# Attention of the last quad in feature form, with a turn back through TensorE, and a moved transfer

## The chip, the cores and the metric

One Trainium2 chip; the kernel runs on all 8 NeuronCores of it, each on 16 of the 128 graphs. A core has five engines with their own instruction streams: TensorE (PE in the profile), VectorE (DVE), ScalarE (ACT), GpSimd (POOL) and SyncE (SP), which here only issues DMA transfers. They meet at semaphores. The metric is the device time of the slowest core in microseconds (us).

## The reference

Two layers of masked attention over 128 graphs of 128 nodes and 512 features, 8 heads of 64, each with a residual and a layer norm:

```
def layer(x, adj, W, b, out_projection):
    q, k, v = (x @ W[n] + b[n] for n in "qkv")          # split into 8 heads of 64
    scores = einsum('bqhd,bkhd->bhqk', q, k) / 8 + mask  # mask: -1e9 where adj is 0
    attn = softmax(scores)
    out = einsum('bhqk,bkhd->bqhd', attn, v)             # back to 512 features
    return out @ Wo + bo if out_projection else out
x = layernorm(x + layer0(x))      # with Wo
x = layernorm(x + layer1(x))      # without
```

## The kernel before

A core works on quads of four graphs: `G` = 4 quads per layer, so steps 0 to 3 are layer 0 and steps 4 to 7 layer 1; `LAST` is 7, and `b` counts the graphs 0 to 3 of a quad. A step does keys, queries and values of its quad as split float32r products on TensorE, the scores, then the attention of the quad before. VectorE masks the scores, ScalarE takes the exponentials, GpSimd divides by the row sums (`normalise_probs`), VectorE transposes the probabilities in 32x32 blocks (`turn_blocks`), and four DMA transfers from SP's queue move the blocks to their place (`turn_probs`, into `prob_t`). Every order is written by hand: each engine's program is a list of calls, and an engine runs its list strictly in that order, so a call that waits holds back all that stands behind it.

Attention of layer 1 comes in two forms. In feature form (`attend`), the values are the stationary operand: eight matmuls with 128 moving columns leave the 512 features on partitions. To reach tokens again, VectorE transposes blocks (`turn_attention`), and four DMA transfers carry them into place (`carry_attention`, into `att_lo`) before the residual sum. In token form (`attend_tokens`, `head_tokens`), the probabilities are the stationary operand: sixteen matmuls with 64 moving columns leave tokens on partitions, and the residual sum reads the bank of PSUM directly. Before, the four graphs of the last quad use token form (`by_tokens`); graph 3 is done in two halves (`last_values`, `last_attention`). The form also sets the layout in which `turn_blocks` writes (`by_head`).

The last step (`last_step` on TensorE and ScalarE, the part under `s == LAST` on SP, `end_of_program` on VectorE, the lines behind the loop on GpSimd) finishes quads 6 and 7 together. `a` is quad 6 there. Quad 6 is attended in feature form, its four carries are split over the queues of SP (graphs 0 and 1) and of ScalarE (2 and 3), and its residual sums lie with GpSimd (`residual1`). For quad 7 VectorE does the sums (`residual_tokens`) and the statistics; GpSimd takes the power and the shift; ScalarE applies both (`normalise_rows`), except for graph 3, which VectorE normalises at the very end. `values_out` copies a graph's values from PSUM to SBUF on ScalarE, and attention waits for that copy (`v_set`) and for the probabilities (`prob_t_in`).

Of the kernel before, what the change touches and what calls it, by code (L numbers as in the profile page):

```python
# [23 lines left out]
ALU = mybir.AluOpType  # L24
ACT = mybir.ActivationFunctionType

P = 128
NODES = 128
D = 512
H = 8  # L30
HD = D // H
NC = D // P
QB = 4
# [14 lines left out]
def adj_resnorm_kernel(nc, x_tok, x_feat, adj, wts, biases, out):  # L48
# [3 lines left out]
    with ExitStack() as ctx:  # L52
# [38 lines left out]
        x1_turned_pair = sb("x1_turned", [P, 2, D])  # L91
        x1_turned = [x1_turned_pair[:, i, :] for i in range(2)]

        turned_last = sb("turned_last", [P, 2 * D])

        mask = [sb(f"mask{l}", [P, NODES]) for l in range(2)]
# [93 lines left out]
        shift_set = sem("shift_set")  # L190
        ln_set = sem("ln_set")
        last_ln_set = sem("last_ln_set")

        x1_turned_set = sem("x1_turned_set")
        x1_bias_set = sem("x1_bias_set")
# [67 lines left out]
        def by_tokens(a, b):  # L263


            return a == LAST

        def blocks_before(a, b):

# [54 lines left out]
        def _(sp):  # L324
# [67 lines left out]
            def step(s):  # L392
# [29 lines left out]
                if s == LAST:  # L422
                    carry_attention(sp, a, 0)
                    turn_probs(LAST, 0)
                    carry_attention(sp, a, 1)
                    turn_probs(LAST, 1)
                    turn_probs(LAST, 2)
                    turn_probs(LAST, 3)
                    for q in range(a, LAST + 1):
                        for b in range(QB):  # L430
                            store_y(sp, q, b)
                    return
# [49 lines left out]
        def _(pe):  # L482
# [104 lines left out]
                    last = head_tokens(HALF_ATTENTION[i], LAST, QB - 1, h)  # L587
                last.then_inc(att_done, 1)

            def attend_tokens(a, b):  # L590

                pe.wait_ge(prob_t_in[b], 64 * (a + 1))
                pe.wait_ge(v_set, QB * a + b + 1)
                for h in range(H):
                    last = head_tokens(att_bank(a, b), a, b, h)
                last.then_inc(att_done, 1)

            def step(s):
                a = s - 1
# [70 lines left out]
            def last_step():  # L670
                a = LAST - 1
                masked = 2 * QB * LAST
                pe.wait_ge(x_hi_set, X_BEFORE + QB * LAST + QB)
                pe.wait_ge(x_lo_set, X_BEFORE + QB * LAST + QB)
                for m in range(NC):

                    pe.wait_ge(masked_set, masked - 4 + m + 1)
                    keys(LAST, m)
                for m in range(NC):

                    pe.wait_ge(at1_blocks_set, QB * (a - 1 - G) + m + 1)
                    queries(LAST, m)
                pe.wait_ge(k_set, NC * (LAST + 1))
                values(a, 1)
                pe.wait_ge(q_set, NC * (LAST + 1))
                scores(LAST, 0)
                scores(LAST, 1)
                scores(LAST, 2)
                pe.wait_ge(v_set, QB * a + 2)
                scores(LAST, 3)  # L690


                pe.wait_ge(masked_set, masked + 3)
                attend(a, 0)
                pe.wait_ge(masked_set, masked + 4)
                attend(a, 1)
                values(a, 2)
                values(a, 3)
                pe.wait_ge(masked_set, masked + 5)
                attend(a, 2)  # L700
                pe.wait_ge(masked_set, masked + 6)
                attend(a, 3)
                pe.wait_ge(masked_set, masked + 7)
                values(LAST, 0)
                pe.wait_ge(masked_set, masked + 8)
                values(LAST, 1)
                attend_tokens(LAST, 0)
                values(LAST, 2)
                attend_tokens(LAST, 1)
                attend_tokens(LAST, 2)  # L710


                pe.wait_ge(v_set, QB * LAST + 1)
                pe.wait_ge(at1_blocks_set, blocks_before(a, 2) + 1)
                last_values(0)
                last_values(1)
                pe.wait_ge(prob_t_in[QB - 1], 64 * (LAST + 1))
                last_attention(0)
                last_attention(1)
# [11 lines left out]
        def _(act):  # L731
# [36 lines left out]
            def exps(a, b, halves=(0, 1)):  # L768

                for i in halves:  # L770
                    act.wait_ge(masked_set, 2 * (QB * a + b) + i + 1)
                    for n in range(NC):
                        last = act.activation(prob[b][:, i, n, :], prob[b][:, i, n, :], ACT.Exp,  # L773
                                              bias=neg_max[b][:, i, n:n + 1], scale=-1.0,
                                              accum_out=row_sum[b][:, i, n:n + 1])
                    last.then_inc(exp_set, 1)

            def last_values_out(i):
                cols = slice(i * D // 2, (i + 1) * D // 2)
# [62 lines left out]
            def last_step():  # L842
# [12 lines left out]
                exps(LAST, 3)  # L855
                values_out(LAST, 0)
                carry_attention(act, a, 2)
                carry_attention(act, a, 3)
                values_out(LAST, 1)
                normalise_rows(a, 0)  # L860
                values_out(LAST, 2)
                normalise_rows(a, 1)
                normalise_rows(a, 2)
                normalise_rows(a, 3)
                last_values_out(0)
                last_values_out(1)
                for b in range(QB - 1):
                    normalise_rows(LAST, b)
# [7 lines left out]
        def _(dve):  # L876
# [121 lines left out]
                dve.tensor_tensor(total, attention_turned(b), total, ALU.add).then_inc(sum_set, 1)  # L998

            def residual_tokens(a, b):  # L1000
                dve.wait_ge(att_done, QB * a + b + 1)
                dve.wait_ge(last_x_in[b], 16)
                dve.tensor_tensor(res_of(a, b), ring[att_bank(a, b)][:], res_of(a, b), ALU.add).then_inc(sum_set, 1)  # L1003

# [42 lines left out]
            def finish_start(f, b):  # L1047
                if layer_of(f) == 0:
                    residual0(f, b)
                elif by_tokens(f, b):  # L1050
                    residual_tokens(f, b)
                else:
                    residual1(f, b)
# [113 lines left out]
        def _(pool):  # L1167
# [39 lines left out]
            def step(s):  # L1207
# [21 lines left out]
                if s < LAST:  # L1229
                    for b in range(0 if s == 0 else 2, QB):  # L1230
                        x_low(s + 1, b, raw_of(b))
                if s == 0:
                    pool.wait_ge(rows_in, 16 * 2)
                if s == 1:
                    pool.wait_ge(bo_set, 1)
# [5 lines left out]
                normalise_probs(s, 2)  # L1241

            pool.memset(minus_half[:], -0.5).then_inc(consts_set, 1)
            pool.wait_ge(consts_set, 1)
            x_low(0, 0, x_raw[0])
            x_low(0, 2, x_raw[2])
# [66 lines left out]
```

## Time and profile before

| | |
|---|---|
| median of 3 runs | 392.36 us (392.36 to 393.11) |
| profiled execution, device time | 392.23 us |
| its span, slowest core (core 2) | 390.4 us |
| spans of all cores | 387.5 to 390.4 us |
| TensorE busy | 380.3 us (97%) |
| VectorE, ScalarE, GpSimd busy | 247.9, 205.1, 176.1 us |
| mean granted clock of TensorE, core 2 | 0.994 |

The span runs from the first to the last instruction of a core; the device time is 1.83 us longer. Times in the rows below count from the span's start. A busy share is a mean over the whole program; what counts here is the last 30 us, in which the two last quads are finished.

### The profile page before, as it was taken

To read this page: it belongs to the slowest core of one execution; us is meant where nothing else is said; L and a number is where in the kernel's file an instruction comes from. 1 tells how busy PE (TensorE), PEld (TensorE's weight loads), DVE (VectorE), ACT (ScalarE), POOL (GpSimd) and SP (SyncE) were. 2 spreads that over 40 slices of the span, in tenths; PEclk is the share of its full clock that TensorE was granted. 3 is DMA by queue.
4 is the path that set the end of the run, shared out by engine and by line. 5 is a ranking of instruction groups with operands and counts; after the bars stand their busy time and mean duration, and the time that the engine had idled before them with its cause. 6 is when DMAs were issued, how large, how long until landed. Compare 5 with 4: busy or idle time off the path is not lost.

```text
span 390.4 us, 7484 instructions; the slowest of 8 cores (387.5 to 390.4 us)
## 1 busy us (share of the span) xinstructions
PE 380.3 (97%) x2490; PEld 322.2 (83%) x2490; DVE 247.9 (63%) x893; ACT 205.1 (53%) x651; POOL 176.1 (45%) x174
## 2 busy tenths in 40 slices
PE   6999999999999999999999999999999999999993
PEld 6988887888888888889888898888888888888883
DVE  3552944384941949708499666792499529829856
ACT  3654963493232951428944269033484339528533
POOL 1150267243855428616209637464057304513573
PEclk9999999999999999999999999999999999999997
DMA  7999974513468043679433683356627671665684
GB/s 193 269 232 211 172 226 103 173 38 73 125 169 248 1 109 80 187 183 304 101 119 88 181 235 94 79 151 151 214 47 169 178 255 36 144 178 182 153 230 163
DMA packets 55191, 60.94 MB, mean 156 GB/s; under 512 B 6464, under 2 KB 39488, under 8 KB 55104
## 3 DMA queue, kind: packets, MB, share of 16 engines
q1 hardware_dynamic: 51168, 58.62, 56.8%
q10 hardware_dynamic: 3984, 1.84, 2.0%
q8 instruction: 20, 0.33, 0.4%
q14 instruction: 19, 0.16, 0.1%
HBM read 27.93 MB, written 15.73 MB: 112 GB/s over the span
## 4 chain that ended last, share of the span: by engine, by line
PE 83%; DMA 4%; SPq 4%; DVE 3%; ACT 2%; ACTq 2%; issue 1%; POOL 1%; POOLq 0%; DVEq 0%
PE ring L512 38%; PE ring L521 31%; PE ring L548 6%; PE ring L559 6%; PE ring L490 2%; SPq L374 2%; DMA prob_t<-prob_t 2%; ACTq L316 2%; ACT prob L773 2%; DMA x_raw<-x_feat 2%; SPq L316 1%; DVE norm L1009 1%; DVE prob L945 1%; DMA prob_t<-prob 1%; DVE x_raw L1003 1%
## 5 line engine op out<-in xcount | busy, mean ns | idle before, releaser
L1180 POOL TENSOR_TENSOR prob<-prob,inv_sum 128x512 f32<-128x512 f32 x64 | 66.9, 1071 | 98.8 <-DVE inv_sum L953 98.8
L945 DVE CUSTOM_DVE_ANT_0 prob<-ring,mask 128x128 f32<-128x128 f32 x256 | 55.3, 286 | 84.6 <-PE ring L548 84.6
L773 ACT ACTIVATE prob<-prob,neg_max 128x128 f32<-128x128 f32 x256 | 99.0, 394 | 11.3 <-DVE neg_max L945 11.3
L753 ACT ACTIVATE k_full<-ring,bk_col 128x512 f32<-128x512 f32 x32 | 37.2, 1212 | 69.2 <-PE ring L512 65.7
L1170 POOL TENSOR_TENSOR xt_lo<-x_raw,xt_hi 128x512 fp32r<-128x512 f32 x30 | 42.1, 1422 | 26.8 <-DVE xt_hi L903 26.8
L759 ACT ACTIVATE q_full<-ring,bq_col 128x512 f32<-128x512 f32 x32 | 22.1, 690 | 57.8 <-PE ring L512 57.8
L512 PE MATMUL ring<-xt_hi,w_hi_q 128*128 128x512 f32 x128 | 50.2, 392 | 0.0
L512 PE MATMUL ring<-xt_hi,w_lo_q 128*128 128x512 f32 x128 | 49.8, 389 | 0.0
L512 PE MATMUL ring<-xt_lo,w_hi_q 128*128 128x512 f32 x128 | 49.8, 389 | 0.0
L773 ACT ACTIVATION_READ_ACCUMULATOR prob<-prob,neg_max 128x1 f32 x256 | 49.6, 194 | 0.0
L521 PE MATMUL ring<-w_hi_v,xt_hi 128*128 128x512 f32 x124 | 49.3, 398 | 0.0
L521 PE MATMUL ring<-w_hi_v,xt_lo 128*128 128x512 f32 x124 | 48.3, 390 | 0.0
L521 PE MATMUL ring<-w_lo_v,xt_hi 128*128 128x512 f32 x124 | 48.3, 389 | 0.0
L512 PE MATMUL ring<-xt_hi,w_hi_k 128*128 128x512 f32 x120 | 46.8, 390 | 0.0
L512 PE MATMUL ring<-xt_lo,w_hi_k 128*128 128x512 f32 x120 | 46.7, 389 | 0.0
L512 PE MATMUL ring<-xt_hi,w_lo_k 128*128 128x512 f32 x120 | 46.7, 389 | 0.0
L1188 POOL TENSOR_TENSOR norm<-norm,minus_half 128x1 f32<-128x1 f32 x32 | 18.2, 569 | 53.1 <-DVE norm L1015 51.4
L548 PEld LDWEIGHTS ring<-k_full,q_full 64*128 64x128 f32 x512 | 29.2, 188 | 2.8 <-issue 2.8
L548 PE MATMUL ring<-k_full,q_full 64*128 64x128 f32 x512 | 30.7, 275 | 0.0
L1175 POOL TENSOR_TENSOR x_res<-x_res,bo_row 128x512 f32<-128x512 f32 x16 | 20.0, 1279 | 22.3 <-DMA x_res<-x_tok 22.3
L512 PEld LDWEIGHTS ring<-xt_hi,w_hi_q 128*128 128x128 f32 x128 | 24.0, 188 | 5.2 <-issue 0.2
L512 PEld LDWEIGHTS ring<-xt_lo,w_hi_q 128*128 128x128 f32 x128 | 24.0, 188 | 5.2 <-issue 0.2
(100 smaller groups left out, 687.8 us busy)
## 6 DMA issues: line engine op xcount, KB each, us to landing
x_raw<-x_feat SPq DMA_DIRECT2D x32, 256.0 KB, 5.8
prob_t<-prob SPq DMA_DIRECT2D x64, 128.0 KB, 2.7
prob_t<-prob_t SPq DMA_DIRECT2D x60, 128.0 KB, 2.7
x_res<-x_tok SPq DMA_DIRECT2D x28, 256.0 KB, 4.9
x_feat<-x_turned SPq DMA_DIRECT2D x64, 64.0 KB, 2.1
x_tok<-x_res SPq DMA_DIRECT2D x16, 256.0 KB, 2.4
out<-x_res SPq DMA_DIRECT2D x12, 256.0 KB, 2.9
att_lo<-x_turned SPq DMA_DIRECT2D x24, 64.0 KB, 2.1
```

The costliest lines, as they stand in the source:

```text
L512: last = pe.matmul(ring[bank][:], wp[:, c, cols], xp[:, c, :], start=(c == 0 and n == 0), stop=(c == NC - 1 and n == 2))
L521: last = pe.matmul(ring[bank][:], xp, wp[:, c, :], start=(c == 0 and n == 0), stop=(c == NC - 1 and n == 2))
L548: last = pe.matmul(ring[2 * b + e][:, c * NODES:(c + 1) * NODES], q_full[rows, c, tok], k_full[rows, c, tok], start=True, stop=True)
L559: last = pe.matmul(ring[att_bank(a, b)][e * HD:(e + 1) * HD, c * NODES:(c + 1) * NODES], v_of(a, b)[:, h * HD:(h + 1) * HD], by_head(prob_ ...
L753: act.activation(key_columns(m), key_bank_view(s, m), ACT.Identity, bias=bk_col[layer_of(s)][:, m:m + 1]).then_inc(k_set, 1)
L759: act.activation(q_full[:, m, :], ring[m][:], ACT.Identity, bias=bq_col[layer_of(s)][:, m:m + 1]).then_inc(q_set, 1)
L773: last = act.activation(prob[b][:, i, n, :], prob[b][:, i, n, :], ACT.Exp, bias=neg_max[b][:, i, n:n + 1], scale=-1.0, accum_out=row_sum[b ...
L945: last = dve.tensor_tensor_reduce(prob[b][:, i, n, :], score_bank(b, i)[:, n, :], mask[layer][:], -SCALE, BIG, ALU.add, ALU.min, neg_max[b ...
L1170: pool.tensor_tensor(features(xt_lo[s % 2], b), raw_view(raw), features(xt_hi[s % 2], b).bitcast(F32), ALU.subtract).then_inc(x_lo_set, 1)
L1175: pool.tensor_tensor(x_res[b][:], x_res[b][:], bo_row[:], ALU.add).then_inc(x_res_set, 1)
L1180: pool.tensor_tensor(prob[b][:, i], prob[b][:, i], inv_sum[b][:, i, :].unsqueeze(2).to_broadcast([P, NC, NODES]), ALU.mult).then_inc(norm_ ...
L1188: pool.tensor_tensor(rstd[b], var_eps[b], minus_half[:], ALU.pow).then_inc(rstd_set, 1)
```

## The change

For graphs 0 to 2 of the last quad attention is in feature form too (`by_tokens` now holds for graph 3 alone). ScalarE copies the result from PSUM to SBUF (`attention_out`), and TensorE turns it back to tokens with four 128x128 matmuls in transpose mode against an identity (`turn_back`), into the same bank; VectorE's residual sum waits for that (`att_back`). GpSimd makes the identity at the start and in step 0. On SP the carry of graph 3 of quad 6 now stands behind that of graph 1; it was on ScalarE's queue. ScalarE's list at the end has another order.

```diff
@@ by_tokens
-            return a == LAST
+            return a == LAST and b == QB - 1
@@ SP, step(s), s == LAST
                     carry_attention(sp, a, 0)
                     turn_probs(LAST, 0)
                     carry_attention(sp, a, 1)
+                    carry_attention(sp, a, 3)
                     turn_probs(LAST, 1)
                     turn_probs(LAST, 2)
                     turn_probs(LAST, 3)
@@ TensorE (attend_tokens is removed)
+            def turn_back(b):
+
+                pe.wait_ge(att_out_set, b + 1)
+                if b == 0:
+                    pe.wait_ge(identity_set, 2)
+                for c in range(NC):
+                    last = pe.matmul(ring[att_bank(LAST, b)][:, c * P:(c + 1) * P], att_out[b][:, c * P:(c + 1) * P],
+                                     identity[:], start=True, stop=True, is_transpose=True)
+                last.then_inc(att_back, 1)
@@ TensorE, last_step
                 values(LAST, 1)
-                attend_tokens(LAST, 0)
+                attend(LAST, 0)
                 values(LAST, 2)
-                attend_tokens(LAST, 1)
-                attend_tokens(LAST, 2)
+                turn_back(0)
+                attend(LAST, 1)
+                attend(LAST, 2)
...
                 last_values(0)
+                turn_back(1)
+                turn_back(2)
                 last_values(1)
@@ ScalarE
+            def attention_out(b):
+                act.wait_ge(att_done, QB * LAST + b + 1)
+                act.activation(att_out[b][:], ring[att_bank(LAST, b)][:], ACT.Copy).then_inc(att_out_set, 1)
@@ ScalarE, last_step
                 carry_attention(act, a, 2)
-                carry_attention(act, a, 3)
                 values_out(LAST, 1)
+                attention_out(0)
                 normalise_rows(a, 0)
+                normalise_rows(a, 1)
                 values_out(LAST, 2)
-                normalise_rows(a, 1)
+                attention_out(1)
+                attention_out(2)
+                last_values_out(0)
                 normalise_rows(a, 2)
                 normalise_rows(a, 3)
-                last_values_out(0)
                 last_values_out(1)
@@ VectorE
             def residual_tokens(a, b):
-                dve.wait_ge(att_done, QB * a + b + 1)
+                dve.wait_ge(att_back, b + 1)
@@ GpSimd, step 0, behind x_low
+                    pool.wait_ge(identity_set, 1)
+                    pool.affine_select(out=identity[:], in_=identity[:], pattern=[[-1, P]], base=0, channel_multiplier=1,
+                                       compare_op=ALU.is_equal, fill=0.0).then_inc(identity_set, 1)
@@ GpSimd, start
             pool.memset(minus_half[:], -0.5).then_inc(consts_set, 1)
+            pool.memset(identity[:], 1.0).then_inc(identity_set, 1)
```

Two places in the order of the programs. SP's queue in the last step, up to the first store of quad 6; `att_lo` rows are carries (`bv1_row` holds graph 3), `prob_t1` to `prob_t3` are the probabilities of graphs 1 to 3. Before:

```order
L316 DMA att_lo<-x1_turned 128x1x128 x4
L374 DMA prob_t0<-prob_t1 128x1x256 x4
L316 DMA att_lo<-x1_turned 128x1x128 x4
L374 DMA prob_t1<-turned_last 128x1x256 x4
L374 DMA prob_t2<-prob0 128x1x256 x4
L374 DMA prob_t3<-prob1 128x1x256 x4
L309 DMA out<-x_res0 128x512
```

And now:

```order
L321 DMA att_lo<-x1_turned 128x1x128 x4
L379 DMA prob_t0<-prob_t1 128x1x256 x4
L321 DMA att_lo<-x1_turned 128x1x128 x4
L321 DMA att_lo<-bv1_row 128x1x128 x4
L379 DMA prob_t1<-turned_last 128x1x256 x4
L379 DMA prob_t2<-prob0 128x1x256 x4
L379 DMA prob_t3<-prob1 128x1x256 x4
L314 DMA out<-x_res0 128x512
```

Four issues of the carry of graph 3 stand ahead of the twelve for the probabilities of graphs 1 to 3.

ScalarE's list from the last copy of values of the last quad's graph 0 on; `v_other1` and `v_other2` are values of graphs 1 and 2, `v_other3` the two halves of graph 3, `x_res` rows are `normalise_rows` of quad 6. Before:

```order
L766 ACTIVATE v_first1<-ring6 128x512
L316 DMA att_lo<-bo_row 128x1x128 x4
L316 DMA att_lo<-bv1_row 128x1x128 x4
L766 ACTIVATE v_other1<-ring7 128x512
L787 ACTIVATE x_res0<-x_res0,shift,norm 128x512
L766 ACTIVATE v_other2<-ring1 128x512
L787 ACTIVATE x_res1<-x_res1,shift,norm 128x512
L787 ACTIVATE x_res2<-x_res2,shift,norm 128x512
L787 ACTIVATE x_res3<-x_res3,shift,norm 128x512
L782 ACTIVATE v_other3<-ring6 128x256
L782 ACTIVATE v_other3<-ring2 128x256
```

And now:

```order
L321 DMA att_lo<-bo_row 128x1x128 x4
L777 ACTIVATE v_other1<-ring7 128x512
L791 ACTIVATE att_out0<-ring0 128x512
L802 ACTIVATE x_res0<-x_res0,shift,norm 128x512
L802 ACTIVATE x_res1<-x_res1,shift,norm 128x512
L777 ACTIVATE v_other2<-ring1 128x512
L791 ACTIVATE att_out1<-ring7 128x512
L791 ACTIVATE att_out2<-ring1 128x512
L797 ACTIVATE v_other3<-ring6 128x256
L802 ACTIVATE x_res2<-x_res2,shift,norm 128x512
L802 ACTIVATE x_res3<-x_res3,shift,norm 128x512
L797 ACTIVATE v_other3<-ring2 128x256
```

One group of transfers has left the list, three copies of attention are new in it, and the copy of the values of graph 2 now stands behind the normalisation of quad 6's graph 1.

## Rows read from the trace of the kernel before

**Rows 1.** The profile page's head.

```profile
span 390.4 us, 7484 instructions; the slowest of 8 cores (387.5 to 390.4 us)
```

**Rows 2.** The chain that ended last: start us, us, what.

```profile
377.00 1.29 POOL x_res L1200
```

**Rows 3.** Timeline of ScalarE: start us, us, engine, line, operation, [idle before <-releaser].

```profile
366.99 3.24 ACTq L316 DMA_DIRECT2D att_lo<-bo_row  x4
370.33 4.00 ACTq L316 DMA_DIRECT2D att_lo<-bv_row  x4
374.43 0.60 ACT L766 ACTIVATE v_other<-ring 128x512 f32<-128x512 f32 x1 [6.91 <-issue]
...
376.11 0.81 ACT L787 ACTIVATE x_res<-x_res,shift,norm 128x512 f32<-128x512 f32 x1
```

**Rows 4.** Timeline of TensorE; a float32 matmul leaves two records.

```profile
361.82 2.13 PE L559 MATMUL ring<-prob_t,v_other 128*64 128x128 f32 x32
...
369.54 2.15 PE L569 MATMUL ring<-v_first,prob_t 128*64 128x64 f32 x32
...
375.17 4.06 PE L569 MATMUL ring<-v_other,prob_t 128*64 128x64 f32 x64 [0.52 <-ACT v_other L766]
379.16 0.39 PE L579 MATMUL ring<-w_hi_v,xt_hi 128*128 128x256 f32 x1
...
382.22 2.14 PE L569 MATMUL ring<-v_other,prob_t 128*64 128x64 f32 x32
```

**Rows 5.** Timeline of VectorE.

```profile
378.31 0.69 DVE L1009 BATCH_NORM_STATS2 norm<-x_res 128x6 f32<-128x512 f32 x1 [2.55 <-POOL x_res L1200]
...
379.33 0.69 DVE L1003 TENSOR_TENSOR x_raw<-ring,x_raw 128x512 f32<-128x512 f32 x1
...
384.58 0.42 DVE L1025 TENSOR_TENSOR x_raw<-ring,x_raw 128x256 f32<-128x256 f32 x1
...
385.39 0.41 DVE L1025 TENSOR_TENSOR x_raw<-ring,x_raw 128x256 f32<-128x256 f32 x1
```

**Rows 6.** Lines L579, L490 (7 to 13 us), L626: ns min/median/max, first and last start.

```profile
L579 PE MATMUL ring<-w_lo_v,xt_hi x8: 281/283/283, 379.4 to 381.9; 128*128 128x256 f32 x8
...
L490 PE MATMUL ring<-xt_lo,w_hi_k x8: 415/415/415, 8.8 to 12.0; 128*128 128x256 f32 x8
...
L626 PE MATMUL ring<-x_turned x2: 590/590/591, 58.4 to 58.8; 128*128 128x512 f32 x2
```

**Rows 7.** Line L963, blocks of probabilities: 0 to 350 us, then 355 to 380 us.

```profile
L963 DVE STREAM_TRANSPOSE prob_t<-prob x28: 668/672/715, 49.2 to 330.9; 128x512 f32<-128x512 f32 x28
...
L963 DVE STREAM_TRANSPOSE prob_t<-prob x2: 1130/1130/1130, 360.3 to 361.3; 128x512 f32<-128x512 f32 x2
```

**Rows 8.** Timeline of GpSimd, from the start and in the tail.

```profile
4.61 1.27 POOL L1170 TENSOR_TENSOR xt_lo<-x_raw,xt_hi 128x512 fp32r<-128x512 f32 x1 [3.79 <-DVE xt_hi L903]
...
42.05 2.04 POOL L1180 TENSOR_TENSOR prob<-prob,inv_sum 128x512 f32<-128x512 f32 x2 [12.21 <-DVE inv_sum L953]
...
375.23 0.27 POOL L1193 TENSOR_SCALAR shift<-norm 128x1 f32<-128x1 f32 x1
377.00 1.28 POOL L1200 TENSOR_TENSOR x_res<-att_lo,x_res 128x512 f32<-128x512 f32 x1 [1.50 <-DMA att_lo<-bv_row]
```

**Rows 9.** Timeline of SP's queue: DMA issues of one line together.

```profile
359.84 2.49 SPq L316 DMA_DIRECT2D att_lo<-x_turned  x4
...
370.35 6.72 SPq L374 DMA_DIRECT2D prob_t<-prob  x8
```

**Rows 10.** SP's issues of probabilities, 376.4 to 377.1 us: ns min/median/max.

```profile
L374 SPq DMA_DIRECT2D prob_t<-prob x2: 603/606/609, 375.8 to 376.5; - x2
```

**Rows 11.** DMA issues, 362.4 to 365.0 us: count, KB each, median us to landing.

```profile
prob_t<-prob_t SPq DMA_DIRECT2D x4, 128.0 KB, 2.7
```

**Rows 12.** DMA issues, 370.34 to 373.6 us.

```profile
prob_t<-prob SPq DMA_DIRECT2D x4, 128.0 KB, 3.8
```

**Rows 13.** Busy time by stretch of PE, PEld, DVE, ACT, POOL; clock, DMA share, GB/s.

```profile
369.50:384.40 14.90, 14.35 (x165) 13.08 (x164) 10.37 (x25) 5.93 (x10) 10.16 (x17) 1.00 0.73 206
```

More of the change, by code:

```diff
@@ L92, in adj_resnorm_kernel @@
         x1_turned = [x1_turned_pair[:, i, :] for i in range(2)]
+        att_out = [sb(f"att_out{b}", [P, D]) for b in range(QB - 1)]
+        identity = sb("identity", [P, P])
         turned_last = sb("turned_last", [P, 2 * D])
@@ L192, in adj_resnorm_kernel @@
         last_ln_set = sem("last_ln_set")
+        identity_set = sem("identity_set")
+        att_out_set = sem("att_out_set")
+        att_back = sem("att_back")
         x1_turned_set = sem("x1_turned_set")
@@ L588, in last_attention @@
                 last.then_inc(att_done, 1)
[L590 to L596, printed above, removed]
+            def turn_back(b):
[6 more added lines that the diff above has]
+                last.then_inc(att_back, 1)
             def step(s):
@@ L1049, in finish_start @@
                     residual0(f, b)
-                elif by_tokens(f, b):
+                elif f == LAST:
                     residual_tokens(f, b)
```

## The prediction

> **What bounds the kernel now.** The slowest core's span is 390.4 us [rows 1] and the change touches only its last 20 us, so I read those engine by engine. The chain that ended last does not run through TensorE there: it comes from ScalarE's own DMA issues, then GpSimd's residual sum of graph 3 of quad 6 at 377.00 [rows 2], then VectorE to the end. ScalarE [rows 3] issues two groups of four "carry" transfers, from 366.99 to 374.33, and cannot copy values meanwhile: the copy for graph 1 of the last quad starts at 374.43, though TensorE had finished those values at 369.54, where its next work begins [rows 4]. TensorE idles 0.52 us before 375.17 for it. VectorE waits 2.55 us for GpSimd and has no gap from 378.31 to its last pieces: 1.02 us of statistics, 5.25 us for three graphs (1.75 us each, 379.33 to 384.58), then the two halves of the last graph at 384.58 and 385.39 [rows 5]. TensorE ends at 382.22 + 2.14 = 384.36. So VectorE sets the end, TensorE is one microsecond behind it, and **385.39, the start of VectorE's second half, is the number to follow**: what comes after it (statistics, power, normalisation, store) is the same in both kernels.
>
> **Cheaper attention.** Attention by tokens cost 2.15 us for graph 0 and 4.06 us for graphs 1 and 2. In feature form two graphs cost 2.13 us, 1.07 us each [rows 4]. That is 3.2 us in place of 6.2: 3.0 us less on TensorE.
>
> **The turns back.** Each is four full-array matmuls with 128 moving columns. No row shows one. The nearest has the same stationary size and 256 columns [rows 6]; 24 of those took 379.16 to 382.22, so 0.128 us each, and four make 0.5 us. Below that, the feature-form rows, 1.07 / 8 = 0.13 us per matmul of two passes, give 0.27 us for four single passes. Above, the plain float32 matmul of 512 columns has two records 0.4 us apart [rows 6]; a quarter of the columns in two passes is 0.2 us, so 0.85 us for four. I take 0.5, because that row shares the stationary size; the bounds are 0.3 and 0.85. Three turns make 1.5 us, so TensorE keeps a saving of 1.5 us. *The Trainium skill, "TensorE: Matmul & The Clock Gate", section "Part 4: PE-mode transpose", gives about 275 ns for a 128x128 bf16 transpose inside a kernel; as an estimate that makes 1.1 us per turn, and the sum below would come out 1.0 us later.*
>
> **ScalarE** gains three copies of 128x512, 0.6 us each like its row at 374.43 [rows 3]. The copy for graph 0 lies beside values 2 on TensorE (2.8 us, half of 363.95 to 369.54 [rows 4]), those for graphs 1 and 2 beside the wait for transfers and the first half of the last values (1.53 us): nothing. Without that cover the third would cost 0.6 us.
>
> **The transposes on VectorE.** The feature layout took 0.67 us per half in earlier quads, the token layout 1.13 us here [rows 7]. Six halves save 2.7 us of VectorE before 370, so GpSimd scales graphs 2 and 3 over a microsecond sooner and can begin the residual sums sooner. The third sum still waits for the carry of graph 2, which ScalarE issues as before.
>
> **The moved transfer.** The carry of graph 3 leaves ScalarE, which is free at 366.99 + 3.24 = 370.23, so values 1 are copied near 371. GpSimd waited 1.50 us for this carry before 377.00; now it lands before 373.5, and the sum can follow the shift that ends at 375.5 [rows 8]. VectorE's statistics could then start near 376.9, 1.4 us sooner.
> But SP is a serial queue, already full here. From 359.84 to 370.35 it issued four groups of four, 2.63 us each, without a pause, and went on to 377.07 [rows 9]. The moved group stands ahead of the probabilities of graphs 1, 2 and 3 and takes the slot up to 370.35. Graph 1's now go out from 370.35, graph 2's from 372.98, graph 3's from 375.61. The last of four issues starts 2.49 - 0.61 = 1.88 us into a group [rows 9, 10], for graph 2 at 374.86. On an undisturbed queue it lands 2.7 us after issue [rows 11], at **377.6**; while ScalarE issued beside SP that took 3.8 us [rows 12], but ScalarE issues nothing after 370.23 now. So what is queued behind the moved group is attention of graphs 1 to 3, and TensorE waits for it.
>
> **The sum, by TensorE's new order.** Attention 0 ends near 370.6, values 2 near 373.4, turn 0 near 373.9. Attention 1 waits for its probabilities: last issue 372.23, landing 375.0, end 376.1. Attention 2 needs values 2 copied, and ScalarE now normalises graph 1 of quad 6 first: even with that shift as late as now (375.5), 0.81 us for the normalisation [rows 3] and 0.6 us for the copy end at 376.9. The probabilities at 377.6 come later and decide. Attention 2 ends at 377.65 + 1.07 = 378.7; first half values + 1.53 = 380.25; turn 1 at 380.75; turn 2 at 381.25; second half values at 382.8; last attention + 2.14 = 384.9. VectorE takes graph 1 at 380.8, graph 2 at 382.55, the first half (0.81 us) at 384.3 and the second at **385.1**, just after TensorE's end. Against 385.39 that is 0.3 us sooner: the TensorE time that is saved and the earlier statistics both go into the new wait for SP.
> With turns of 0.3 us the second half starts at 384.9 (0.5 sooner); with 0.85 us TensorE ends at 385.6 and it starts at 385.65 (0.25 later).
> The identity costs GpSimd one fill ahead of 3.79 us of waiting and one selection ahead of 12.21 us of waiting [rows 8]: nothing, and if each took as long as a 128x512 sum (1.3 us) still nothing.
> The profiled execution took 392.23 us, 1.83 more than its span; the median is 392.36. Minus 0.3: 392.1. A measurement of this kernel can tell about 0.2% (0.8 us) from no change.
>
> **Rivals.**
> *A. The turns do not overlap.* If each matmul pays the 0.283 us that a 256-column one lasts [rows 6], a turn takes 1.13 us. TensorE then ends at 386.2, and the second half starts 0.8 us later than now: 393.2, on the border of no change. For it: no row shows this form. Against it: every other stream of matmuls here overlaps. Chance 0.12.
> *B. Slower: SP stays slow.* The eight issues from 370.35 took 6.72 us, 0.84 each where 0.66 is usual, and landed in 3.8 us [rows 9, 12]. If that is the queue's own load and not ScalarE's, two groups cost 1.4 us more and the landing 1.1 us more: graph 2's probabilities come at 380.1 and the second half 2.2 us later than now, 394.6. It decides from a landing at 377.9 (the sign is lost) and passes the bound at 378.7. Against it: the last two of those eight, with ScalarE silent, took 0.6 us each [rows 10]. Chance 0.11.
> *C. The clock falls.* TensorE would stand still for 1.1 and 1.5 us ahead of attentions 1 and 2. It kept full clock from 369.5 to 384.4 [rows 13] with one gap of 0.52 us. At the lower of its two levels (1.2 GHz in place of 2.4) an early 256-column matmul lasted 415 ns against 283 [rows 6]; the 7.2 us of work after 377.6 would grow by 3.4 us at that ratio, by 7.2 if it doubles: 397. Against it: between the gaps TensorE does a turn and an attention. Chance 0.05. *The Trainium skill, "TensorE: Matmul & The Clock Gate", "Part 1: The HAM clock gate", says that idling closes the gate to half rate, and Part 4 that transposes do not count as busy in the same way, which speaks for this rival; the trace of before has no longer gap in its tail to try it on.*
> *D. Faster: SP keeps up.* If graph 2's probabilities land by 376.9, values 2 decide; with turns of 0.3 us the second half starts near 384.2, 1.2 us sooner: 391.2. For it: less traffic is in flight than before. Against it: twelve issues of 0.61 us [rows 10] would each have to be 0.06 us shorter. Chance 0.22.
>
> **How the numbers follow.** The forecast, 392.1, has 0.50. Half of A stays within 0.2%, so "same" has 0.56; "slower" has the other half, B and C, 0.22; "faster" is D, 0.22. The range runs from D to past A and leaves out C and most of B: 391.2 to 393.4.
>
> **What would show it.** Right: SP's issues unbroken from 359.84 to about 378; TensorE waiting twice for a probability transfer, one to two microseconds each; VectorE's graph 1 held by its turn and not by GpSimd; GpSimd's third wait for a carry gone. Wrong: attention 2 right behind attention 1 (then D), turns over 0.85 us (A), SP issues over 0.8 us after 371 (B), attention that takes twice as long (C).

## The result: slower by two thirds of a per cent

| | before | after |
|---|---|---|
| median device time | 392.48 us (4 runs, 392.36 to 393.11) | 395.29 us (4 runs, 395.19 to 395.86) |
| ratio, 95% interval | | 1.0066 (1.0050 to 1.0081) |
| profiled execution, device time | 392.23 us | 395.86 us |
| span, slowest core | 390.4 us, core 2 | 394.1 us, core 6 |
| spans of all cores | 387.5 to 390.4 us | 390.3 to 394.1 us |

The forecast was 392.1 us, the top of its range 393.4 us. The head of the page after, and the engines' busy times:

```profile
span 394.1 us, 7419 instructions; the slowest of 8 cores (390.3 to 394.1 us)
...
PE 380.7 (97%) x2454; PEld 321.7 (82%) x2454; DVE 246.7 (63%) x893; ACT 207.0 (53%) x654; POOL 176.9 (45%) x176
```

TensorE executes fewer instructions than before (2454 against 2490) and yet is not less busy (380.3 us before). The span and mean granted clock of two cores say where to look:

```profile
core 5: 390.3 us, clock 0.998
core 6: 394.1 us, clock 0.984
```

**The clock fell.** Busy time by stretch on core 6, with the columns of [rows 13] (the granted clock is the third figure from the end):

```profile
375.00:377.00 2.00, 0.89 (x16) 0.85 (x16) 1.68 (x5) 0.29 (x1) 1.50 (x4) 1.00 0.59 123
377.00:379.00 2.00, 0.25 (x6) 0.04 (x2) 1.00 (x3) 0.60 (x1) 1.01 (x3) 0.85 0.83 211
379.00:385.00 6.00, 6.00 (x35) 5.67 (x36) 0.32 (x1) 1.77 (x4) 0.06 (x1) 0.50 0.52 153
385.00:387.00 2.00, 2.00 (x19) 1.87 (x17) 1.90 (x5) 0.71 (x2) 0.41 (x1) 0.94 0.61 228
```

and the same stretch on core 5:

```profile
377.00:379.00 2.00, 1.31 (x18) 1.14 (x19) 0.82 (x3) 0.76 (x2) 0.95 (x3) 1.00 0.91 209
379.00:385.00 6.00, 5.79 (x64) 5.52 (x63) 3.87 (x10) 4.03 (x7) 1.26 (x3) 1.00 0.61 214
```

In 379 to 385 us both TensorEs are busy almost without a pause, but core 6 executes 35 matmuls and core 5 64: 0.50 is 1.2 GHz, 1.00 is 2.4 GHz. Before, the clock was 1.00 through the tail [rows 13]. What TensorE did before it fell stands in its timeline on core 6 (same columns as [rows 4]; L565 is attention, L602 the turns, L575 the last attention):

```profile
373.82 0.60 PE L602 MATMUL ring<-identity,att_out 128*128 128x128 f32 x4
376.11 1.09 PE L565 MATMUL ring<-prob_t,v_other 128*64 128x128 f32 x16 [1.70 <-DMA prob_t<-turned_last]
378.96 1.97 PE L565 MATMUL ring<-prob_t,v_other 128*64 128x128 f32 x16 [1.75 <-DMA prob_t<-prob]
...
383.59 1.84 PE L602 MATMUL ring<-identity,att_out 128*128 128x128 f32 x8
...
386.79 2.16 PE L575 MATMUL ring<-v_other,prob_t 128*64 128x64 f32 x32
```

and on core 5:

```profile
373.64 0.60 PE L602 MATMUL ring<-identity,att_out 128*128 128x128 f32 x4
375.87 1.09 PE L565 MATMUL ring<-prob_t,v_other 128*64 128x128 f32 x16 [1.63 <-DMA prob_t<-turned_last]
377.69 1.09 PE L565 MATMUL ring<-prob_t,v_other 128*64 128x128 f32 x16 [0.73 <-DMA prob_t<-prob]
...
380.26 1.04 PE L602 MATMUL ring<-identity,att_out 128*128 128x128 f32 x8
...
382.65 2.14 PE L575 MATMUL ring<-v_other,prob_t 128*64 128x64 f32 x32
```

On both, TensorE stands still ahead of attention 1 and again ahead of attention 2, each time for a transfer of probabilities. On core 6 the second standstill is 1 us longer, the clock falls within it, and attention 2 takes 1.97 us in place of 1.09, two turns 1.84 in place of 1.04. The other six cores went the same way as core 6: standstills of 1.45 to 2.31 us ahead of attention 1 and 1.00 to 1.75 ahead of attention 2, then 0.50 (on core 4 only from 0.34 us into attention 2, and for half as long). Core 5 alone kept full speed. ScalarE's new order held nothing up here: on every core both standstills end with a transfer.

VectorE has to wait for the turn. On core 6 (as in [rows 5], with line numbers 17 higher):

```profile
384.68 0.69 DVE L1020 TENSOR_TENSOR x_raw<-ring,x_raw 128x512 f32<-128x512 f32 x1 [6.61 <-PE ring L602]
...
388.99 0.42 DVE L1042 TENSOR_TENSOR x_raw<-ring,x_raw 128x256 f32<-128x256 f32 x1
```

and on core 5:

```profile
380.89 0.69 DVE L1020 TENSOR_TENSOR x_raw<-ring,x_raw 128x512 f32<-128x512 f32 x1 [3.00 <-PE ring L602]
...
385.20 0.41 DVE L1042 TENSOR_TENSOR x_raw<-ring,x_raw 128x256 f32<-128x256 f32 x1
```

From graph 1 to the second half VectorE takes 4.31 us on either core; the whole difference is when the turn is done.

**One number for all runs.** The prediction followed the start of VectorE's second half. Cores start their tails at different times, so from here on I count it from SP's first carry issue on the same core (359.84 in [rows 9]) and call it **the tail**: 25.55 in the rows of before, 25.26 by the forecast. Mean over the eight cores: before 25.53 (25.02 to 25.93), after 28.16 (25.29 on core 5, up to 29.37). These 2.63 us are 0.67% of 392.48, about the whole of the ratio.

The rows above split it. From the start of attention 2 to VectorE's second half core 5 takes 7.51 us (377.69 to 385.20) and core 6 10.03 (378.96 to 388.99). The other cores take 10.03 to 10.07, core 4 9.03. Attention 2 itself starts 18.56 us after the first carry issue on average. So the mean tail of 28.16 is 18.56 us until the probabilities are there, 7.5 us of work at full clock and 2.1 us that the low clock adds. By the forecast attention 2 starts at 17.81, and 7.45 us follow.

In the first four runs below (fill_both, fill_second, token_moved, plain_turn) cores 4 to 7 were slower than cores 0 to 3, so no ratio is given for them and their tails are read on cores 0 to 3.

SP's queue on core 6 (as in [rows 9]):

```profile
360.07 2.49 SPq L321 DMA_DIRECT2D att_lo<-x_turned  x4
...
367.88 2.52 SPq L321 DMA_DIRECT2D att_lo<-bv_row  x4
370.50 2.49 SPq L379 DMA_DIRECT2D prob_t<-turned_last  x4
373.09 6.35 SPq L379 DMA_DIRECT2D prob_t<-prob  x8
```

It is full from 360.07 to 379.44, with the moved carry in front of three groups of probabilities, as forecast. The last eight issues took 4.99 to 6.35 us on the eight cores.

### The profile page after: what moved, and what is told of

Its sections match the earlier page's. It is cut to its first block, busy times and chain, and to the rows that moved or that the text cites. A ratio compares the mean times of both kernels' runs of the same rounds, so it can differ in the third digit from the quotient of the medians.

```text
span 394.1 us, 7419 instructions; the slowest of 8 cores (390.3 to 394.1 us)
## 1 busy us (share of the span) xinstructions
PE 380.7 (97%) x2454; PEld 321.7 (82%) x2454; DVE 246.7 (63%) x893; ACT 207.0 (53%) x654; POOL 176.9 (45%) x176
## 4 chain that ended last, share of the span: by engine, by line
PE 93%; DMA 2%; SPq 1%; DVE 1%; issue 1%; POOL 0%; ACT 0%; POOLq 0%
PE ring L518 43%; PE ring L527 32%; PE ring L554 8%; PE ring L565 7%; PE ring L496 2%; DMA x_raw<-x_feat 2%; SPq L379 1%; PE ring L585 1%; DMA prob_t<-prob 1%; DVE norm L1026 0%; DVE x_raw L1020 0%; PE ring L602 0%; PE ring L634 0%; ACT xt_hi L749 0%; POOLq L52 0%
```

## The experiments

My theory after this: the two standstills that the moved transfer makes bring the clock down, and that is the loss. Rivals: the loss is in the later landing alone, at any clock; it lies in the transposes on TensorE; or the feature form itself costs time. All ratios below are against the kernel before on the same chip, which took 398.11 us in the second set (fill_both_2, reorder, carry_later, token_moved_2) and 392.62 in the third. The only trace of the kernel before is that of the result above, so the tails of all sets are held against its 25.53.

### Work in the standstills that does nothing else

The kernel after, with matmuls into a bank that nobody reads, ahead of the two attentions (in fill_second the second call alone). If the clock is the loss, it goes; if the landing is, it stays.

```diff
+            def fill(n):
+                pe.wait_ge(at1_blocks_set, blocks_before(LAST - 1, 3) + 1)
+                for _ in range(n):
+                    pe.matmul(ring[5][:], xt_hi[LAST % 2][:, 0, 0:P], w_hi["v"][:, 0, :], start=True, stop=True)
...
                 turn_back(0)
+                fill(7)
                 attend(LAST, 1)
+                fill(4)
                 attend(LAST, 2)
```

> The changed kernel with seven 128x512 matmuls into an unused bank ahead of attention 1 and four ahead of attention 2, about 1.6 and 0.9 us of work in the two waits. Nothing else differs. Theory 1 (the standstills drop the clock, the low clock costs the time): granted clock 1.00 through the tail on every core, two turns in 1.04 us as on core 5, VectorE's second half 25.3 us after SP's first carry issue, time 392.2 us (391.8 to 392.9). Theory 2 (the later landing of the probabilities costs the time, the clock only a little): 394.5 to 395.5 us. Theory 3 (transposes lower the clock by themselves): clock falls as before, 395 us.

> The changed kernel with four 128x512 matmuls (0.9 us) ahead of attention 2 only; the wait of 1.5 to 2.3 us ahead of attention 1 stays empty. Theory 1 in the form that both standstills together drop the clock: clock full on the cores whose second wait was near 1 us (as on core 5 with 0.73 us), 392 to 393 us. Theory 1 in the form that the first standstill alone does it: clock falls on most cores, 394.5 us or more. Theory 2 (late landing): 394.5 to 395.5 us with a full clock.

> The kernel of fill_both again, for its time: eleven 128x512 matmuls into an unused bank in the two waits of the changed kernel. Theory 1 (the standstills drop the clock and the low clock costs the time): no core's clock falls in the tail, VectorE's second half stands 25.6 to 26.0 us behind SP's first carry issue, as in the four quiet cores of the first run of it, against 25.55 before; time within 0.2% of the kernel before, 392 to 393 us. Theory 2 (late landing): 394.5 us or more.

> The kernel of fill_second again, for its time: four 128x512 matmuls into an unused bank ahead of attention 2 only. In its first run four quiet cores kept the full clock although TensorE stood still for 1.03 to 1.65 us ahead of attention 1. Theory 1 (the second standstill completes what drops the clock): clock full in the tail on at least six cores, 1.000 of the kernel before (0.997 to 1.003). If the first standstill alone were enough: 1.005 or more.

| | ratio (95%) | tail, us | cores whose clock fell in it |
|---|---|---|---|
| after | 1.0066 (1.0050 to 1.0081) | 28.16 | 7 of 8 |
| fill_both | none | 25.88 (cores 0 to 3) | 0 of 8 |
| fill_both_2 | 1.0009 (0.9977 to 1.0041) | 25.94 (25.58 to 26.39) | 0 of 8 |
| fill_second | none | 25.61 (cores 0 to 3) | 0 of 8 |
| fill_second_2 | 1.0016 (0.9996 to 1.0035) | 26.51 | 2 of 8 |

TensorE in fill_both_2, core 6; L609 is the filling:

```profile
376.56 1.87 PE L609 MATMUL ring<-w_hi_v,xt_hi 128*128 128x512 f32 x7
378.58 1.09 PE L565 MATMUL ring<-prob_t,v_other 128*64 128x128 f32 x16 [0.16 <-DMA prob_t<-turned_last]
379.61 1.20 PE L609 MATMUL ring<-w_hi_v,xt_hi 128*128 128x512 f32 x4
381.16 1.09 PE L565 MATMUL ring<-prob_t,v_other 128*64 128x128 f32 x16 [0.35 <-DMA prob_t<-prob]
```

and VectorE's second half there:

```profile
388.66 0.41 DVE L1049 TENSOR_TENSOR x_raw<-ring,x_raw 128x256 f32<-128x256 f32 x1
```

Here both attentions still wait a little for the same transfers; on the other cores at most one of them does. The data come as late as in after: attention 2 starts 18.45 us after the first carry issue on average (18.56 in after). Yet 11 matmuls of no use take 2.2 us off the tail, since from there to VectorE's second half it is now 7.50 us on every core (381.16 to 388.66 here), as on core 5 of after. So the landing alone isn't the loss: with it and full clock the tail is 25.9, 0.4 us over before; the clock makes 2.1 of the other 2.2. The expectation of fill_both, a tail of 25.3, had left the late landing out. Filling the second standstill alone does most of it; on the two cores of fill_second_2 whose clock fell, the first standstill was enough.

fill_second_2 also shows that the length of a standstill alone doesn't settle what the clock does. Core 6, TensorE's timeline and then the stretch behind it:

```profile
374.72 1.90 PE L565 MATMUL ring<-prob_t,v_other 128*64 128x128 f32 x16 [2.42 <-DMA prob_t<-turned_last]
```

```profile
376.00:378.00 2.00, 2.00 (x10) 1.39 (x7) 0.24 (x2) 0.60 (x1) 0.81 (x2) 0.50 0.83 208
```

and the same two views on core 7 of the same execution:

```profile
375.59 1.09 PE L565 MATMUL ring<-prob_t,v_other 128*64 128x128 f32 x16 [2.60 <-DMA prob_t<-turned_last]
```

```profile
376.00:378.00 2.00, 1.81 (x18) 1.12 (x14) 1.23 (x4) 0.60 (x1) 1.02 (x3) 1.00 0.89 204
```

The longer one kept its clock. Core 7 also shows how far a late landing goes by itself: attention 2 starts there 19.70 us after the first carry issue, and with the clock up the tail is still 27.20, 1.7 us over the mean of before.

### The turns as plain matmuls

The kernel after, with the same four matmuls against the identity but not in transpose mode. If transposes bring the clock down, it should hold.

```diff
-                                     identity[:], start=True, stop=True, is_transpose=True)
+                                     identity[:], start=True, stop=True)
```

> The changed kernel with the turns as ordinary float32 matmuls against the identity in place of transpose mode. Theory 1 (standstills): the waits and the clock's fall stay, each turn takes about twice as long (0.85 us in place of 0.43 at full clock), 395.3 to 397 us. Theory 3 (transposes do not keep the clock up, ordinary matmuls would): the clock stays at 1.00 on most cores, 392.5 to 393.5 us.

The clock fell on 3 of 8 cores (0, 4 and 7). Tails on cores 0 to 3: 30.0, 26.40, 26.38 and 26.53. A plain turn left 8 records and lasted 1.05 us on core 0, where the transposed one of after left 4 and lasted 0.60:

```profile
373.70 1.05 PE L602 MATMUL ring<-identity,att_out 128*128 128x128 f32 x8
```

So the clock falls without transposes too (on core 0 behind standstills of 1.81 and 1.53 us); whether it falls less often stays open, since the turn is also longer and the standstill behind it shorter.

### The moved transfers without feature form

The kernel before, with the carry of graph 3 (in token_two_moved of graphs 2 and 3) on SP behind that of graph 1. There are no turns and no cheaper attention. If the queue is at fault, these must lose time. The edit is that of token_two_moved; in token_moved the two lines of graph 2 stay as before.

```diff
                     carry_attention(sp, a, 1)
+                    carry_attention(sp, a, 2)
+                    carry_attention(sp, a, 3)
                     turn_probs(LAST, 1)
...
                 values_out(LAST, 0)
-                carry_attention(act, a, 2)
-                carry_attention(act, a, 3)
                 values_out(LAST, 1)
```

> The kernel before with one part of the change alone: the carry of graph 3 of quad 6 stands on SP behind that of graph 1, not on ScalarE; attention stays in token form, no turns. Theory 1: token attention and values leave TensorE waits of only about 0.6 us each, so the clock stays at 1.00; attention 2 ends near 379.7 by SP's queue and VectorE's second half starts about 0.4 us sooner than before: 391.5 to 392.4 us. Theory 2 (moving the transfer costs by itself, whatever the clock): 393.5 us or more.

> The kernel of token_moved again, for its time: token form kept, the carry of graph 3 moved to SP. In its first run four quiet cores showed standstills of 1.05 to 1.66 us and of 0.33 to 0.47 us ahead of attentions 1 and 2, a full clock on three of them, and VectorE's second half 25.8 to 26.9 us behind SP's first carry issue, against 25.55 before. Theory 1: 392.3 to 393.5 us. Theory 2 (the moved transfer costs the whole 2.8 us by itself): 395 us.

> The kernel before with token attention, and the carries of both graph 2 and graph 3 of quad 6 on SP ahead of the probabilities of graph 1: the wait doubled, no turns. Theory 1 (standing still drops the clock, with no turn needed): TensorE stands still for about 3.5 us ahead of attention 1 and 0.4 us ahead of attention 2, the granted clock falls to 0.5 there on every core, 397 us where the kernel before takes 392.4, a ratio of 1.010 to 1.016. Theory 3 (it takes transposes): full clock and 395 us, a ratio of 1.006.

token_moved: 26.20 on cores 0 to 3, with short falls of the clock on 5 of 8 cores, where a full clock and a gain of 0.4 us had been expected. token_moved_2: 1.0041 (1.0009 to 1.0072), tail 25.97, short falls on two. Its TensorE on core 1 (L570 is attention in token form):

```profile
377.82 2.14 PE L570 MATMUL ring<-v_other,prob_t 128*64 128x64 f32 x32 [0.95 <-DMA prob_t<-turned_last]
380.43 2.16 PE L570 MATMUL ring<-v_other,prob_t 128*64 128x64 f32 x32 [0.47 <-DMA prob_t<-prob]
```

token_two_moved: 1.0066 (1.0042 to 1.0089) where 1.010 to 1.016 had been expected, tail 29.30, and the clock fell on all eight cores behind standstills of 3.1 to 4.4 us. Core 4 there, TensorE's timeline and the busy time by stretch (L571 is attention in token form):

```profile
376.46 2.19 PE L571 MATMUL ring<-v_other,prob_t 128*64 128x64 f32 x32 [4.06 <-DMA prob_t<-turned_last]
```

```profile
376.00:378.00 2.00, 1.54 (x26) 1.54 (x27) 1.30 (x4) 1.06 (x2) 1.06 (x3) 0.50 0.90 200
```

So neither turns nor the feature form are needed for the clock to fall. But the loss of token_two_moved is of another kind. Attention 2 starts there 21.33 us after the first carry issue on average, 2.9 later than in token_moved_2 (18.47). From there to VectorE's second half it takes 7.97 us, against 7.34 on the six cores of token_moved_2 that kept their clock: the low clock makes 0.6 us, the wait the rest.

And one moved group alone doesn't make the loss of after. In token_moved_2 attention 2 starts as late as in after, yet the tail is 0.4 us over before and not 2.6 (the ratio by itself leaves room for 0.4 to 2.9 us). Token attention keeps TensorE busy for 2.15 us where feature form takes 1.09, so the waits are 0.47 to 1.09 us and 0.32 to 0.60 in place of 1.45 to 2.31 and 0.73 to 1.75. It was the cheaper attention together with the later data that made standstills of that length. Nor does feature form save anything behind the late data in this order (7.50 us at full clock, 7.34 in token form): the two turns behind attention 2, 1.04 us, take what it saves.

### The carry behind the probabilities of graph 2

The kernel after, with the moved group two places later on SP. If probabilities are what TensorE stands still for, the standstills go; the rival is that the carry is then missed.

```diff
-                    carry_attention(sp, a, 3)
                     turn_probs(LAST, 1)
                     turn_probs(LAST, 2)
+                    carry_attention(sp, a, 3)
```

> The changed kernel with the moved carry two places further back on SP, behind the probabilities of graph 2. Theory 1: attentions 1 and 2 find their probabilities landed (near 372.4 and 375.0 in the time of the trace before), TensorE does not stand still for more than about 1 us, the clock stays full; now GpSimd's fourth sum waits for the carry until 377.7, VectorE's chain of 1.02 + 5.25 us starts at 379.0 and its second half at 386.1 against 385.39: 393.1 us. Theory 3 (transposes lower the clock by themselves): 395 us.

1.0033 (0.9999 to 1.0066), tail 26.70, one core's clock fell. Waits of about 1 us at most had been expected; they were 1.08 to 2.06. On core 2, its slowest, and on five others attention 2 doesn't wait for probabilities any more but for the copy of values 2. TensorE, then ScalarE (L802 normalises, L777 copies values), then GpSimd:

```profile
383.42 1.09 PE L565 MATMUL ring<-prob_t,v_other 128*64 128x128 f32 x16 [1.70 <-ACT v_other L777]
```

```profile
381.98 0.82 ACT L802 ACTIVATE x_res<-x_res,shift,norm 128x512 f32<-128x512 f32 x1 [3.00 <-POOL shift L1210]
382.70 0.58 ACT L777 ACTIVATE v_other<-ring 128x512 f32<-128x512 f32 x1
```

```profile
379.80 1.28 POOL L1217 TENSOR_TENSOR x_res<-att_lo,x_res 128x512 f32<-128x512 f32 x1 [1.67 <-DMA att_lo<-bo_row]
...
384.54 1.28 POOL L1217 TENSOR_TENSOR x_res<-att_lo,x_res 128x512 f32<-128x512 f32 x1 [2.60 <-DMA att_lo<-bv_row]
```

The copy stands on ScalarE behind the normalisation of quad 6's graph 1; that waits 3.00 us for a shift that GpSimd gives only behind the sum of graph 2, and this sum waited 1.67 us for its carry on ScalarE's queue. The moved carry comes late for GpSimd too, by 2.60 us. So TensorE's wait for probabilities has become one for a chain that begins at another transfer; this other place on the queue isn't the cure.

### Useful work in the standstills

The kernel after, with TensorE's own work laid between the attentions: the two halves of the last values go ahead of attention 1 and attention 2, and ScalarE's copies follow. token_reorder is the kernel before with the moved carry and the same idea, without feature form.

```diff
                 turn_back(0)
-                attend(LAST, 1)
-                attend(LAST, 2)
...
                 last_values(0)
+                attend(LAST, 1)
+                last_values(1)
                 turn_back(1)
+                attend(LAST, 2)
                 turn_back(2)
-                last_values(1)
@@ ScalarE
                 values_out(LAST, 2)
-                attention_out(1)
-                attention_out(2)
                 last_values_out(0)
+                attention_out(1)
                 normalise_rows(a, 2)
-                normalise_rows(a, 3)
                 last_values_out(1)
+                attention_out(2)
+                normalise_rows(a, 3)
```

> The changed kernel with real work in the waits: the first half of the last values stands ahead of attention 1, the second half with turn 1 ahead of attention 2, turn 2 behind it, and ScalarE's copies in the same order. Theory 1: TensorE has no standstill over 0.7 us, the clock stays full; by SP's queue attention 2 ends near 379.5 in the time of the trace before, turn 2 near 380.7, VectorE's second half at 383.4 against 385.39: 390.4 us, and up to 391.5 if the probabilities of graphs 2 and 3 land as late as on core 6 of the changed kernel. Theory 2 (late landing costs the time): 394 us or more.

> The kernel of reorder again, for its time. In its first run VectorE's second half stood 23.6 to 24.2 us behind SP's first carry issue on seven cores and 25.3 on one, against 25.0 to 25.9 before. If that is what the time goes by: 1.5 us less than the kernel before, 0.996 of it (0.994 to 0.999).

> The kernel before with token attention, the carry of graph 3 on SP and the reordering alone: the first half of the last values ahead of attention 1, the second ahead of attention 2, with ScalarE's copies in that order; no turns. Tells what the feature form itself is worth in that order. By the rows of before attention 2 ends at 381.8, VectorE takes graph 2 at 381.9 and starts its second half at 384.4: 1.0 us sooner than before and 1.0 us later than with the turns. Ratio 0.9975 (0.996 to 0.999), full clock. If the feature form is worth nothing: as low as reorder_2.

| | ratio (95%) | tail, us |
|---|---|---|
| reorder | 0.9968 (0.9934 to 1.0003) | 24.09 |
| reorder_2 | **0.9937 (0.9916 to 0.9957)** | 23.83 (23.81 to 23.89) |
| token_reorder | 0.9974 (0.9958 to 0.9989) | 24.75 (24.54 to 24.83) |

In none of the three did the clock fall before the last attention (on core 0 of reorder it fell 0.6 us before that ended, on the other cores not before TensorE was done). reorder_2 on core 7, its slowest:

```profile
375.65 1.09 PE L565 MATMUL ring<-prob_t,v_other 128*64 128x128 f32 x16
...
378.21 0.60 PE L602 MATMUL ring<-identity,att_out 128*128 128x128 f32 x4
378.74 1.09 PE L565 MATMUL ring<-prob_t,v_other 128*64 128x128 f32 x16
380.53 0.66 PE L602 MATMUL ring<-identity,att_out 128*128 128x128 f32 x4 [0.70 <-ACT att_out L789]
381.40 2.15 PE L575 MATMUL ring<-v_other,prob_t 128*64 128x64 f32 x32 [0.21 <-DMA prob_t<-prob]
```

Both attentions start without a wait, as on every core of reorder_2. Its median, 390.48 us, beats the kernel before (392.62 us in that set), and its interval lies well below that of after. Of the gain in the tail, 1.70 us, the order and the moved carry make 0.78 (token_reorder), the feature form with its turns the other 0.92. What the ratio holds beyond 1.70 us (it says 2.5, with 1.7 to 3.3 in the interval) I didn't locate.

## Why the prediction was wrong

**The step that failed is rival C, "The clock falls".** The sum ran TensorE at full clock to the end. C had the mechanism and the place, "TensorE would stand still for 1.1 and 1.5 us ahead of attentions 1 and 2", but a chance of 0.05, and the range left it out. The runs showed 0.50 on seven of eight cores; that adds 2.1 us to the mean tail, and it goes when the standstills are filled (fill_both_2). What spoke against it, "between the gaps TensorE does a turn and an attention", was no protection: with 0.60 us of turn before the first standstill and 1.09 us of attention between the two the clock stayed up on one core of eight. The sign that I had named for it, "attention that takes twice as long", is there: 1.97 us in place of 1.09. Its price was wrong the other way. I took 3.4 to 7.2 us, for all 7.2 us of work behind the gap; measured on core 6 against core 5 it is 2.5 us. (Attention 2 starts 18.89 us after the first carry issue there and 17.78 on core 5, 1.11 later; the tails are 28.92 and 25.29, 3.63 apart; 3.63 - 1.11 = 2.52.) The clock came back at 385.2, before the last attention, and only the work up to turn 1 counts for VectorE's graph 1: from the start of attention 2 it took 3.20 us on core 5 (377.69 to 380.89) and 5.72 on core 6 (378.96 to 384.68), 2.52 apart.

*The Trainium skill, "TensorE: Matmul & The Clock Gate", "Part 1: The HAM clock gate", says that an idle TensorE falls back to half rate. The trace agrees on the direction, 0.50 on seven cores behind short waits; it also shows waits without it, 1.63 and 0.73 us on core 5 here and 2.60 us on core 7 of fill_second_2.* I had used that sentence for C and then weighed it at 0.05, because the trace of before had no second standstill to try it on. That is a reason for a wide range, not for a small chance.

**Mis-sized: when graph 2's probabilities land.** By my sum attention 2 starts 17.8 us after the first carry issue. Core 5 gave 17.78; the mean is 18.56, up to 19.33. What I had too short is the time of SP's issues: the last one of graph 2 starts 15.03 us after the first carry issue on core 5, where the sum has 15.02, and 15.33 to 16.61 on the others; it then lands 2.6 to 2.8 us later, 2.7 in the sum. Graph 1's probabilities were late for the other reason: their last issue is in time, but landed 3.3 to 3.9 us after it began, so the first standstill was 1.45 to 2.31 us and not 1.1. Both are what rival B names, at a third of its price: 0.75 us on average ahead of attention 2, of which 0.68 stands in the tail at full clock (25.94 in fill_both_2, 25.26 by the forecast).

**What held.** With the clock up, the sum came out: the tail was 25.29 on core 5, against 25.26 by the forecast. A turn was put at 0.5 us with 0.3 and 0.85 as bounds; it measured 0.60 from start to end, and 0.44 more for the second of two (1.04 - 0.60). Each of its four records lasts 0.27 us, and the next starts 0.11 us after it. *The Trainium skill, "TensorE: Matmul & The Clock Gate", "Part 4: PE-mode transpose", gives about 275 ns for a 128x128 bf16 transpose inside a kernel, as an estimate 1.1 us per turn; the trace agrees on the single one, here in float32, but not with the sum of four, as the four overlap.* Rival A fell with that. GpSimd's wait of 1.50 us for the carry of graph 3 before 377.00 [rows 8] is gone; on core 6 that sum starts at 373.92:

```profile
371.79 1.30 POOL L1217 TENSOR_TENSOR x_res<-att_lo,x_res 128x512 f32<-128x512 f32 x1
...
373.92 1.27 POOL L1217 TENSOR_TENSOR x_res<-att_lo,x_res 128x512 f32<-128x512 f32 x1
```

The sum of graph 2 in the row above it, which I had expected to go on waiting for ScalarE's carry, doesn't wait either. VectorE's graph 1 is held by the turn, not by GpSimd. The selection that makes the identity lasted 0.30 us at 30.90, far ahead of its use. Those terms I had put at nothing, and they cost nothing that the trace shows.

So GpSimd was earlier than forecast, and with it VectorE's statistics: VectorE was through with graph 0 at 378.07 on core 6 (384.68 - 6.61) and had nothing to do until the turn. In the sum that changed nothing, since TensorE decided. The better order rests on it: in reorder_2 on core 7 VectorE takes graph 1 18.96 us after the first carry issue, sooner than it took graph 0 before (379.33 - 359.84 = 19.49).

**The sign.** "Faster" and "same" had 0.78. The measured loss, 0.66%, was in the 0.22 for "slower", though by C and not by the half of A and by B that made most of it.

## What to carry to other kernels

When a change makes TensorE wait where it did not, price the clock together with the wait: here 1.1 us of later data became 3.6 us of later end (core 6 against core 5). Work that is made cheaper just where its data come late lengthens that wait. The remedy was not a faster transfer but an order in which TensorE has work that needs no transfer while it would wait; the same amount of work, laid ahead of and between the two attentions, turned 0.66% of loss into 0.63% of gain. And a transfer that is moved to relieve one queue lengthens the path of everything behind it on the other: count the issues ahead of the data that the busiest engine needs next.

## What was not expected of the hardware

- Standstills of 1.0 to 2.3 us with one attention of 1.09 us between them took the clock to 0.50 on seven of eight cores, and on core 6 it rose again at 385.2, with work without a pause from 378.96 on. Of two waits in one execution the longer (2.60 us) kept full clock and the shorter (2.42) lost it. I can't say what decides between them.
- At 0.50 the attention in feature form (128 moving columns) took 1.97 us in place of 1.09, while the sixteen matmuls of 64 moving columns of token form took 2.19 us (token_two_moved, core 4) in place of 2.15 [rows 4]: their time doesn't follow the clock.
- A float32 matmul in transpose mode left one record where the plain one left two, and a turn took 0.60 us against 1.05.
- SP's issues differ between cores of one execution: the same eight took 4.99 us on one and 6.35 on another.
